# Causal linear attention: scores laid out by halves of a tile, v kept once instead of exchanged

## The edit

Scores of the first half of a tile now lie on partitions 0 to 63 and those of the second half on 64 to 127, with both heads of a pair side by side in one pass of 128 columns. `from_scores` takes one head and one half at a time, on the 64 rows of that half. v is copied once from PSUM into `v_heads`, even heads and odd heads apart with zeros between; the exchange on the queue and the spread into `v_pairs` are gone. The output o of the attention lies in two PSUM banks, one for each half, and y moves to a bank that `scores` also writes, so `scores` waits for the copy of y of two tiles before.

```diff
-        v_parts = sb("v_parts", [P, 2, 3, DIM])
-        v_pairs = sb("v_pairs", [P, 2, HEADS // 2, 2 * HD])
+        v_heads = sb("v_heads", [P, 2, 2 * VSTEP])          # VSTEP = DIM + HD
...
+        def o_banks(n):
+            return psum[:, 6:8, 0:P] if n == LAST else psum[:, 2:4, 0:P]
+        def v_by_head(p):
+            return v_heads[:, p, :].rearrange("p (b x) -> p b x", b=2)[:, :, 0:DIM]\
+                .rearrange("p b (a y) -> p a b y", y=PAIR)[:, :, :, 0:HD]
...
-            def swap_v(n, p):
-                sp.wait_ge(v_used, n + 1)
-                for half in range(2):
-                    to, rows = (slice(h * HALF, (h + 1) * HALF) for h in (1 - half, half))
-                    sp.dma_start(v_parts[to, p, 1, :], v_parts[rows, p, 2 * half, :]).then_inc(v_swapped, 16)
...
             def move_v(n, p):
                 act.wait_ge(v_ready, n + 1)
-                for half in range(2):
-                    rows = slice(half * HALF, (half + 1) * HALF)
-                    last = copy(v_parts[rows, p, 2 * half, :], b_v[rows], ACT.Copy)
-                last.then_inc(v_used, 1)
-
-            def spread_v(n, p):
-                act.wait_ge(v_swapped, 32 * (n + 1))
-                if at(n, 1):
-                    act.wait_ge(o_ready, n)
-                for odd in range(2):
-                    rows = slice(odd * HALF, (odd + 1) * HALF)
-                    src = v_parts[rows, p, odd:odd + 2, :].rearrange("k h (a b c) -> k h a b c", b=2, c=HD)[:, :, :, odd, :]
-                    last = copy(v_pairs[rows, :, :, odd * HD:(odd + 1) * HD], src, ACT.Copy)
-                last.then_inc(v_spread, 1)
+                if at(n, 2):
+                    act.wait_ge(o_ready, n - 1)
+                copy(v_by_head(p), b_v.rearrange("p (a b c) -> p a b c", b=2, c=HD), ACT.Copy).then_inc(v_used, 1)
...
             def add_to_state(half, parity, slot):
+                rows = slice(half * HALF, (half + 1) * HALF)
...
-                                  feat_k(slot)[:, pair], v_parts[:, parity, 2 * half, pair], start=False, stop=True,
-                                  skip_group_check=True)
+                                  feat_k(slot)[rows, pair * PAIR:(pair + 1) * PAIR], v_by_head(parity)[rows, pair],
+                                  start=False, stop=True, skip_group_check=True)
...
                 for k in range(KT):
                     for half in range(2):
                         span = slice(half * HALF, (half + 1) * HALF)
-                        column = (2 * k + half) * HALF
-                        for odd in range(2):
-                            for r in range(4):
-                                rows = slice(32 * r, 32 * r + 32)
-                                last = mm(b_scores[odd * HALF:(odd + 1) * HALF, r, column:column + HALF],
-                                          kT[rows, k, span], qT_heads[rows, k, odd, span], start=True, stop=True)
+                        for r in range(4):
+                            rows = slice(32 * r, 32 * r + 32)
+                            last = mm(b_scores[span, r, k * P:(k + 1) * P].rearrange("p (a q) -> p a q", a=2),
+                                      kT[rows, k, span], qT_heads[rows, k, :, span], start=True, stop=True)
...
-            def from_scores(o):
-                for half in range(2):
-                    for k in range(KT):
-                        for r in range(4):
-                            column = k * P + half * HALF
-                            last = mm(o[r * PAIR:(r + 1) * PAIR, column:column + HALF], v_pairs[:, half, 4 * k + r, :],
-                                      scores_sb[:, r, 2 * k + half, :], start=False, stop=True, skip_group_check=True)
+            def from_scores(o, parity, first):
+                for k in range(KT):
+                    for odd in range(2):
+                        for half in range(2):
+                            rows = slice(half * HALF, (half + 1) * HALF)
+                            for r in range(4):
+                                column = odd * DIM + (4 * k + r) * PAIR
+                                last = mm(o[r * PAIR:(r + 1) * PAIR, half, k * HALF:(k + 1) * HALF],
+                                          v_heads[rows, parity, column:column + PAIR], scores_sb[rows, r, 2 * k + odd, :],
+                                          start=first and half == 0 and k == 0 and odd == 0, stop=True, skip_group_check=True)
...
                     pe.wait_ge(kT_ready, t + 1)
                     pe.wait_ge(qT_ready, 2 * t + 2)
+                    if at(t, 2):
+                        pe.wait_ge(y_used, t - 1)
                     scores(t)
```

More of the change, by code:

```diff
@@ L32 @@
 PAIR = 2 * HD
+VSTEP = DIM + HD
 LARGE_HALVES = (slice(DIM, DIM + FFN // 2), slice(DIM + FFN // 2, DIM + FFN))
@@ L146, in build_program @@
         x1_blocks = feat[:, 0:4, :].rearrange("p a d -> p (a d)")
-        x1T_flat = v_parts[:].rearrange("p a b d -> p (a b d)")[:, 0:KT * GROUP * P]
+        x1T_flat = v_heads[:].rearrange("p a d -> p (a d)")[:, 0:KT * GROUP * P]
         x1T = x1T_flat.rearrange("p (j k n) -> p k j n", j=GROUP, k=KT)
@@ L154, in build_program @@
         rstd2 = sb("rstd2", [P, GROUP])
-        b_qk, b_y, b_acc, b_o = bank[0:4]
+        b_qk, b_acc, b_bcast = bank[0], bank[1], bank[3]
         LAST = TILES - 1
         def y_bank(n):
-            return {LAST - 1: bank[4], LAST: bank[6]}.get(n, b_y)[:, 0:DIM]
-        def o_bank(n):
-            return (bank[5] if n == LAST else b_o)[:, 0:DIM]
+            return bank[{LAST - 1: 4}.get(n, 5)][:, 0:DIM]
+        def o_banks(n):
[3 more added lines that the diff above has]
+                .rearrange("p b (a y) -> p a b y", y=PAIR)[:, :, :, 0:HD]
         b_ksum = b_acc[:, 0:DIM]
@@ L189, in build_program @@
                              "factor_w_ready", "zeroed", "w_high", "w_low"))
-        (qT_summed, k_high, k_low, x_high, x_low, qk_ready, v_ready, qk_used, v_used, v_spread, v_swapped, acc_zeroed, ksum_zeroed,
+        (qT_summed, k_high, k_low, x_high, x_low, qk_ready, v_ready, qk_used, v_used, acc_zeroed, ksum_zeroed,
          roped_ready, exp_done, relu_done, feat_ready, carry_ready, ksum_ready, ksum_used, den_done,
@@ L195, in build_program @@
              "qT_summed", "k_high", "k_low", "x_high", "x_low", "qk_ready", "v_ready", "qk_used", "v_used",
-             "v_spread", "v_swapped", "acc_zeroed", "ksum_zeroed", "roped_ready", "exp_done", "relu_done", "feat_ready", "carry_ready", "ksum_ready",
+             "acc_zeroed", "ksum_zeroed", "roped_ready", "exp_done", "relu_done", "feat_ready", "carry_ready", "ksum_ready",
              "ksum_used", "den_done", "den_inv_done",
@@ L274, in next_tile @@
                 load_tile(t, p)
-            def swap_v(n, p):
-                sp.wait_ge(v_used, n + 1)
-                for half in range(2):
-                    to, rows = (slice(h * HALF, (h + 1) * HALF) for h in (1 - half, half))
-                    sp.dma_start(v_parts[to, p, 1, :], v_parts[rows, p, 2 * half, :]).then_inc(v_swapped, 16)
             def step(t):
-                if has(t, 0):
-                    swap_v(t, t % 2)
                 if has(t, 6):
@@ L295, in _ @@
                 gather(0, s, s, True)
-            tile_steps(step, first=-2, last=TILES - 1)
+            tile_steps(step, first=-2, last=TILES - 7)
             with sp.Fori(1, ROUNDS) as r:
@@ L401, in step @@
                     add_y(t - 2, t % 2, loads_of(t - 2))
-            nc.gpsimd.memset(v_pairs[:], 0.0).then_inc(zeroed, 1)
-            nc.gpsimd.memset(v_parts[:], 0.0).then_inc(zeroed, 1)
+            nc.gpsimd.memset(v_heads[:], 0.0).then_inc(zeroed, 1)
             nc.gpsimd.memset(exponent[:], -0.5).then_inc(zeroed, 1)
@@ L409, in _ @@
             pool.wait_ge(var1_ready, 1)
-            pool.wait_ge(zeroed, 3)
+            pool.wait_ge(zeroed, 2)
             nc.gpsimd.tensor_tensor(rstd1[:], var1[:], exponent[:], ALU.pow).then_inc(rstd1_ready, 1)
@@ L469, in move_o @@
                     act.wait_ge(y_ready, n)
-                o = o_bank(n).rearrange("p (k n) -> p k n", k=KT)
-                copy(oT_high, o, ACT.Copy).then_inc(o_high, 1)
-                copy(oT[:], o, ACT.Copy).then_inc(o_used, 1)
+                o = o_banks(n).rearrange("p h (k q) -> p h k q", k=KT)
+                high, whole = (m.rearrange("p k (h q) -> p h k q", h=2) for m in (oT_high, oT[:]))
+                copy(high, o, ACT.Copy).then_inc(o_high, 1)
+                copy(whole, o, ACT.Copy).then_inc(o_used, 1)
             def move_y(n):
@@ L501, in step @@
                     features(t + 2)
-                if has(t, -1):
-                    spread_v(t - 1, (t - 1) % 2)
                 if has(t, 0):
@@ L528, in _ @@
             copy(tri_r, tri_raw.rearrange("p (a n) -> p a n", a=2), ACT.Copy)
-            act.wait_ge(zeroed, 3)
+            act.wait_ge(zeroed, 2)
             def split_factors(fc, n, s):
@@ L779, in _ @@
             dve.wait_ge(bcast_ready, 1)
```

(46 more changed lines are left out.)

## The program it belongs to

```python
# attention, per sequence of 1024 tokens (8 sequences, DIM 256, 16 heads of 16)
q, k, v = split(x @ w_qkv)
q = elu(rope(q) * SCALE) + 1
k = elu(rope(k) * SCALE) + 1
# scan over tokens t, per head:
kv = kv + outer(k_t, v_t);  ks = ks + k_t
out_t = (q_t @ kv) / max(q_t . ks, 1e-6)
x = layernorm(x + out @ w_out)
# then an MLP whose two weights are softmax-weighted sums of 32 of 64 low-rank products
x = layernorm(x + gelu(x @ W1) @ W2)
```

## The kernel as it stood

| | |
|---|---|
| Median of three runs | 927.67 us |
| The profiled execution's own time | 921.68 us |
| Its span in the profile | 919.9 us |
| TensorE matmul busy | 869.9 us (95%) |
| TensorE weight load busy | 746.7 us (81%) |
| VectorE busy | 679.2 us (74%) |
| ScalarE busy | 560.0 us (61%) |
| GpSimd busy | 340.6 us (37%) |
| Exchange of v on the SyncE queue | 128 transfers, 64.0 KB each |

### Its profile

How to read it: one execution, slowest core, us unless ns; L and a number is a source line. 1 busy time by engine, 2 the same in 40 slices (tenths; PEclk the granted TensorE clock), 3 DMA queues, 4 the chain that set the end, 5 groups by cost and what they waited for, 6 DMA issues and landing times.

```text
span 919.9 us, 35195 instructions
## 1 busy us (share of the span) xinstructions
PE 869.9 (95%) x14144; PEld 746.7 (81%) x14144; DVE 679.2 (74%) x1520; ACT 560.0 (61%) x1294; POOL 340.6 (37%) x408
## 2 busy tenths in 40 slices
PE   3799999999998999999799999999999999999996
PEld 2688888888887888888677997888888888888885
DVE  5688888888887888787566656777777777777764
ACT  3688888888887888787655553444444444444441
POOL 3477777777777777766240000000000000000000
PEclk9899999999999999999999999999999999999998
DMA  5422222222221222211289842222222222222221
GB/s 174 107 67 63 70 61 67 60 68 61 68 72 56 60 68 64 64 56 27 72 217 229 220 101 70 69 68 68 68 68 68 68 68 70 69 69 70 70 53 34
DMA packets 110951, 74.14 MB, mean 81 GB/s; under 512 B 71012, under 2 KB 104420, under 8 KB 110820
## 3 DMA queue, kind: packets, MB, share of 16 engines
q1 hardware_dynamic: 110820, 72.24, 29.6%
HBM read 39.18 MB, written 8.39 MB: 52 GB/s over the span
## 4 chain that ended last, share of the span: by engine, by line
issue 56%; PE 19%; ACT 10%; POOL 10%; DMA 2%; SPq 1%; DVE 1%; POOLq 0%; ACTq 0%; DVEq 0%
PE psum L890 8%; POOL scratch L353 5%; PE psum L967 3%; ACT v_pairs L444 3%; POOL qT L373 3%; POOL w_hl L364 2%; ACT scratch L459 2%; PE psum L945 2%; ACT qT_heads L489 2%; ACT qT_heads L490 2%; PE psum L932 2%; PE psum L989 2%; PE psum L979 1%; PE psum L939 1%; ACT v_parts L432 1%
## 5 line engine op out<-in xcount | busy, mean ns | idle before, releaser
L890 PE MATMUL psum<-wqkv_hl,w_hl 128*128 128x512 f32 (+1 forms) x1536 | 348.5, 375 | 12.9 <-DVE wqkv_hl L621 9.1
L890 PEld LDWEIGHTS psum<-wqkv_hl,w_hl 128*128 128x128 f32 x1536 | 264.1, 191 | 61.1 <-issue 11.5
L1147 PE MATMUL psum<-w_hl,split_store 128*128 128x512 f32 x512 | 181.7, 399 | 0.0
L415 POOL TENSOR_TENSOR rstd<-var,exponent 128x4 f32<-128x4 f32 x16 | 16.1, 1008 | 428.5 <-DVE var L692 428.5
L588 ACT ACTIVATE split_store<-psum 128x512 fp32r<-128x512 f32 x128 | 76.8, 600 | 140.8 <-PE psum L890 140.7
L1149 PE MATMUL psum<-w_hl,split_store 128*128 128x256 f32 x512 | 143.8, 281 | 0.0
L855 DVE TENSOR_TENSOR split_store<-scratch,split_store 128x512 fp32r<-128x512 f32 x128 | 85.8, 685 | 46.1 <-ACT scratch L592 46.0
L1147 PEld LDWEIGHTS psum<-w_hl,split_store 128*128 128x128 f32 x512 | 96.3, 188 | 24.0
L703 DVE TENSOR_TENSOR scores_sb<-psum,const_sb 128x1024 f32<-128x1024 f32 x64 | 78.3, 1224 | 31.8 <-PE psum L967 31.8
L1080 PE MATMUL psum<-split_store 128*128 128x256 f32 (+1 forms) x576 | 92.9, 322 | 5.3 <-DVE split_store L738 5.3
L1149 PEld LDWEIGHTS psum<-w_hl,split_store 128*128 128x128 f32 x512 | 96.8, 189 | 0.8
(11 more groups left out here) (100 smaller groups left out, 1463.4 us busy)
## 6 DMA issues: line engine op xcount, KB each, us to landing
slot<-factors SPq DMA_DIRECT2D x64, 320.0 KB, 4.3
xT_in<-xT SPq DMA_DIRECT2D x64, 128.0 KB, 2.9
stream<-x SPq DMA_DIRECT2D x64, 128.0 KB, 2.9
v_parts<-v_parts SPq DMA_DIRECT2D x128, 64.0 KB, 2.0
scratch<-stream SPq DMA_DIRECT2D x16, 512.0 KB, 3.0
out<-stream SPq DMA_DIRECT2D x16, 512.0 KB, 2.9
v_parts<-feat SPq DMA_DIRECT2D x240, 32.0 KB, 1.9
slot<-w_qkv SPq DMA_DIRECT2D x2, 384.0 KB, 3.9
```

Source lines behind the costliest of these rows:

```text
L890: product = mm(to, left[a], right[b], start=start and first and i == 0, stop=(last and i == 2) or not start, skip_group_check=not start)
L1147: mm(to.rearrange("p (a n) -> p a n", a=2), high, w2_hl[:, :, f, :], start=(f == 0), stop=True, skip_group_check=True)
```

## Expected

TensorE was taken to bound the 64 tiles, its matmul time unchanged; about half of 10.0 us idle before scores, and a little more, would go: 927.7 - 6 = 922 us, between 904 and 941.

## On the chip

Run time went up by 0.78%.

The changed kernel takes 936.80 us, the median of 20 runs (929.78 to 944.04), beside 928.28 us for the kernel before (20 runs, 924.70 to 934.48). The ratio, of means over the fast runs (one run of the changed kernel, 944.04 us, counts as slow and is left out), is 1.0078, with a 95% interval of 1.0055 to 1.0102: slower by about 7 us. The profiled execution took 938.43 us. That of the kernel before took 921.68 us, 6.6 us under its own median, so the two traces stand further apart (16.7 us of span) than the medians (8.5 us).

A forecast was written before the change was run, and what follows sets the result against it.

The forecast's parts named there:

- Spacing of short matmuls: Short matmuls of a tile: 10.8 ns is a floor of issue; scores gain 0.26 us, from-scores lose 0.27 us.
- ScalarE and the exchange off the critical path: ScalarE loses about 1.2 us a tile, the queue the exchange; no TensorE wait ends, so worth little by itself.
- The rival, that columns are the limit: From-scores: 10.8 ns is a column limit; 17 us lost in 64 tiles, 943 us; slower by over 0.5%: 0.26.
- The step that failed: Before scores: of 10.0 us idle, about half goes with the exchange of v, earlier ScalarE copies give a little more.
- the sentence that an unchanged count of instructions leaves TensorE's time unchanged: Scores and from-scores together: same instruction count, so same TensorE time; 0.26 us gained and 0.27 us lost a tile.

## Review

### Why the prediction was wrong

The forecast was 922 us, 6 us faster; the changed kernel took 936.80 us, about 7 us slower. The main cause: TensorE runs out of instructions. Its unrolled stream comes in blocks of 256, each by a transfer of 16 KB, and the new layout issues 256 short instructions in 1.62 us where the old one took about 1.94, and with it the engine stands still longer and oftener until the next block is there. Each of the 174 idle times of over 0.3 us at a block boundary, in all traces, ended 1.2 to 1.6 us after a 16 KB transfer on the instruction queue had ended. In the tile loop this idle time is 32.1 us in the changed kernel and 16.8 us in the kernel before. With every block boundary put at the same place as in the kernel before, the changed kernel still idled 28.6 us and took 421.8 us for 63 tiles against 411.4; the kernel before with its boundaries moved idled 19.9 us and took 417.3. Six long matmuls put in the middle of the run took the changed kernel's idle time down to 8.3 us; the same move in the kernel before took it from 16.8 to 8.6 us.

Step by step:

- Spacing of short matmuls. The prediction read 10.8 ns between the old scores' instructions as a floor of issue, and forecast 0.42 us for the new scores and 0.68 us for the new from-scores. This held: from-scores follow at (0.84 - 0.225) / 59 = 10.4 ns, scores at (0.69 - 0.282) / 31 = 13.2 ns, and a tile without idle time (a clean tile) went from 6.300 to 6.233 us.
- ScalarE and the exchange off the critical path. This held: ScalarE's busy time fell by 70 us, and the kernel became no faster.
- The rival, that columns are the limit and from-scores loses 0.27 us a tile, gave 943 us (927.7 and 17 make 945). The clean tile of 6.233 us rules it out; that the time came out on that side, 936.80 us, has another reason.
- The step that failed: the 10.0 us of idle time before scores were laid to the exchange of v that ran at that time, and half of them were to go with it. With the exchange gone none of it went. It was the wait for the next 256 instructions, and that wait about doubled, from 16.8 to 32.1 us at the boundaries; the 16 KB transfers themselves were no faster without the exchange (medians 0.98 us before, 1.08 us after). Nor is it the loads of x, which now start earlier: with them held back until the short matmuls had begun, the changed kernel still idled 30.2 us and took 1.0068 times the time. The gaps in the kernel before lay 256 instructions apart, or a multiple of it, and stood in the middle of a group in which nothing new is waited for; both could be seen there.
- With it fell the sentence that an unchanged count of instructions leaves TensorE's time unchanged. The count per tile stayed at 379 to 380; how closely 256 of them follow one another changed, and the sentence counted no wait for them.

The sum: four traces of the new layout in the old order of groups (the changed kernel as it is, with one instruction more per tile, with the loads of x held back, and with the boundaries where they were) idle 32.1, 30.2, 30.2 and 28.6 us at the boundaries, two of the old layout (as it is, and with the boundaries moved) 16.8 and 19.9 us. The means differ by 11.9 us. The faster clean tile gives back 64 x 0.067 = 4.3 us, which leaves 7.6 us, beside 7.2 us measured (0.0078 x 928.28; the two medians differ by 8.5). The 63 tiles themselves, in the same six traces, differ by 9.2 us in the mean (423.5 and 414.3). Not in the first sum is the granted clock: after the three longest idle times of the changed kernel's trace it fell to its lower level, 1.2 GHz, for a stretch, about 1.7 us lost in each. The four traces of the new layout have three or four such stretches each between 45 and 455 us, the two of the old layout none and two, so some 4 us more would be due. The agreement of 7.6 and 7.2 is thus partly luck, and the sum is rough.

The Trainium skill, "Runtime: NRT & Kernel Launch", section "Instruction fetch mechanics", says that the instruction store is refilled in 16 KiB blocks of 256 instructions by the sequencer's own DMA queue, and calls the cost of a crossing mostly hidden. The trace agrees on the blocks (transfers of 16,384 bytes; every gap of over 0.45 us put down to issue a multiple of 256 instructions from the next) and not on the cost: at 27 of the 88 crossings between 45 and 455 us the engine stood still for 0.5 to 2.0 us.

Taking the short matmuls apart was no cure as tried: it cost 0.41 us of each clean tile in the changed kernel and 0.34 us in the kernel before, since groups of one shape no longer stood side by side: the shape of the matmuls changes seven times a tile in place of four. The Trainium skill, "TensorEngine Tiling (Array Packing)", section "Key Properties", says that a change of tiling mode drains the engine; the longer clean tiles agree.

What stays open: how much of the idle time the density alone makes. In the tile loop the blocks that ran through in under 2.15 us (16 in the kernel before, 18 in the changed one) took 1.92 and 1.74 us in the mean, and the idle time behind them was 0.67 and 1.17 us. The shorter block gives 0.18 of these 0.50 us; the transfer also began later after the crossing, 0.42 us in place of 0.14. Behind blocks of 2.15 to 4.3 us the idle time doubled too, from 0.30 to 0.64 us. What sets the start of a transfer, which in the idle cases lies between 0.4 us before the crossing and 2.3 us after it, no run here shows; it is also why the time from one crossing to the end of the next idle time varies between 2.2 and 4.7 us. So it is shown that the layout makes the idle time, and in part argued that it does so by its density. Open is also why one instruction more per tile gave 933.2 us with the idle time nearly unchanged (its interval, 1.0011 to 1.0060, overlaps that of the changed kernel).

### What to carry to other kernels

Where an unrolled loop has over a hundred short matmuls in a row, look for idle time of TensorE with no releaser in the middle of a group, and count instructions between such places: multiples of 256, with a 16 KB transfer on the instruction queue ending 1.2 to 1.6 us before the engine goes on, meant here that it waited for its program. Then packing the short matmuls more tightly can cost more than it gains: here 4.3 us were won in the clean tiles and about 12 us of idle time came in. Fewer instructions, or long matmuls between the short ones without a new change of shape, would be the thing to try; neither was run here.

### What the runs showed of the hardware

- In the idle cases a block of 256 instructions was usable about 3.3 us after the crossing of the boundary before: about 1 us until the transfer starts, 0.98 to 1.08 us for the 16 KB, 1.4 us until the next instruction (medians). The last part hardly varies, 1.2 to 1.6 us in 174 cases; the first does, from -0.4 to 2.3 us in the kernels before and after. A run at 1.6 to 1.9 us per 256 instructions cannot be fed at that pace.
- In an undisturbed tile fp32 matmuls of 64 rows by 32 columns with 64 columns streamed (an eighth of the 128x128 form) followed one another every 10.4 ns; those of 128 rows by 32 columns (a quarter of it) every 13 ns. The smaller pieces cost less each, but from-scores needs twice as many.
- Waits that are long over are not free on TensorE: 192 instructions of two such waits took 106 ns each, start to start, and put off its first matmul by 17.6 us.
